# New order inside an attention tile, and ternary weights rounded by ScalarE, clipped by VectorE, written by ScalarE

### Which function is being tuned?

```python
x = x + rwkv6(layernorm(x))
x = x + ffn(layernorm(x))

# rwkv6: xw, xr, xk, xv are mixes of x and the row before it
r = sigmoid(xr @ W_r.T); k = xk @ W_k.T; v = xv @ W_v.T
w = -softplus(-(xw @ W_w.T)) - 0.0001
def step(s, rkvw):                        # per head of 64
    bonus = exp(u + k_t)[..., :, None] * v_t[..., None, :]
    o_t = einsum('bhi,bhij->bhj', r_t, s + bonus)
    s = exp(w_t)[..., None] * s + k_t[..., :, None] * v_t[..., None, :]
o = (o - mean(o)) * rsqrt(var(o) + EPS) * ln_w + ln_b
return (o * r) @ W_o.T

# ffn, INNER = 4096
weight_quant(w): scale = 1 / clip(mean(abs(w)), 1e-5)
                 clip(round(w * scale), -1, 1) / scale
act_quant(x):    scale = 127 / clip(max(abs(x)), 1e-5)
                 clip(round(x * scale), -128, 127) / scale
gate = silu(bitlinear(x, w_gate)); up = bitlinear(x, w_up)
return bitlinear(gate * up, w_down)
```

### Which lines change?

State and masks: the first state of a tile (`state(m, 0)`), the score matmuls (`front`) and both masks are moved from the start of `part_a` into `part_b` of the tile before. In `part_b` the v matmuls and their evacuations are spread between the k pairs, the b matmuls come one pair later, and the four output units use banks 0, 1, 5 and 7 instead of 0 and 1 in turn. Waits are adapted to the banks.

Quantisation: ScalarE computes w/scale + 12582912 in place (which rounds), VectorE clips it in place to 12582912 ± 1, and ScalarE subtracts 12582912 and writes fp8. GpSimd only issues the transfers. There are five staging buffers instead of four, and `neg` is gone.

```diff
-NSTG = 4
-NNEG = 2
+NSTG = 5
+O_BANK = [0, 1, 5, 7]
+DLAG = 1
...
 # GpSimd
-            def cut(i):
-                staged(8 + NCHUNK + i)
-                if i >= NNEG:
-                    gp.wait_ge(v_q8, i - NNEG + 1)
-                gp.tensor_scalar(neg[i % NNEG][:], stg[i % NSTG][:],
-                                 wsc[:, 3 + i // 32:4 + i // 32], None, ALU.is_lt
-                                 ).then_inc(g_neg, 1)
...
 # ScalarE
+            def q_chunk(n):
+                if qn[1] >= qnt_count(n):
+                    return
+                i = qn[0]
+                j = 8 + NCHUNK + i
+                if i == 0:
+                    sc.wait_ge(v_thr, 1)
+                sc.wait_ge(q_stg[j % NSTG], 16 * (j // NSTG + 1))
+                sc.activation(stg[j % NSTG][:], stg[j % NSTG][:], AF.Identity, bias=big_c,
+                              scale=wsc[:, i // 32:i // 32 + 1]).then_inc(s_rw, 1)
+                if i >= LAG:
+                    q_put(i - LAG)
+                qn[0] += 1
+                qn[1] += 1
+            def q_put(i):
+                sc.wait_ge(v_rw, i + 1)
+                if i >= 2:
+                    sc.wait_ge(q_q8[i % 2], 16 * (i // 2))
+                sc.activation(q8[i % 2][:], stg[(8 + NCHUNK + i) % NSTG][:], AF.Identity,
+                              bias=nbig_c, saturate=False).then_inc(s_q8, 1)
...
             def part_b(n):
                 m = n + 1
                 if m < NT:
+                    decay(m, 0)
+                    decay(m, 1)
+                    r_fin(m, 1)
                     for p in range(4):
-                        decay(m, 2 * p)
-                        decay(m, 2 * p + 1)
-                        if p == 0:
-                            r_fin(m, 1)
                         ek(m, p)
+                        if p < 3:
+                            decay(m, 2 * p + 2)
+                            decay(m, 2 * p + 3)
+                        if n >= 0:
+                            v_evac(m, p)
                         sum_chunk(n)
-                    for u in range(4):
-                        v_evac(m, u)
+                        q_chunk(n)
...
+                    q_chunk(n)
                     if m + 2 < NT:
                         ln_rstd(m + 2)
                         ln_apply(m + 2)
+                    for i in range(4):
+                        q_chunk(n)
...
 # VectorE
-                v.wait_ge(g_neg, i + 1)
-                if i >= 2:
-                    v.wait_ge(q_q8[i % 2], 16 * (i // 2))
-                v.scalar_tensor_tensor(q8[i % 2][:], stg[i % NSTG][:], wsc[:, i // 32:i // 32 + 1],
-                                       neg[i % NNEG][:], ALU.is_gt, ALU.subtract, saturate=False
-                                       ).then_inc(v_q8, 1)
+                v.wait_ge(s_rw, i + 1)
+                w = stg[(8 + NCHUNK + i) % NSTG][:]
+                v.tensor_scalar(w, w, BIG - 1.0, BIG + 1.0, ALU.max, ALU.min).then_inc(v_rw, 1)
...
 # VectorE, part_a
-                state(n, 0)
-                mask(n, 0)
                 for c in range(4):
-                    if c == 1:
-                        mask(n, 1)
...
 # VectorE, part_b
                     factors()
+                    state(m, 0)
                     b_copy(m)
+                    mask(m, 0)
...
                         o_add(n, u)
+                        if u == 1 and m < NT:
+                            mask(m, 1)
...
 # TensorE, o_unit
-                if u >= 2:
-                    t.wait_ge(v_x1, 4 * n + u - 1)
...
-                    i = t.matmul(bank(u % 2), on[:, kc, g * 128:(g + 1) * 128],
+                    i = t.matmul(bank(O_BANK[u]), on[:, kc, g * 128:(g + 1) * 128],
...
 # TensorE, part_a
-                front(n, 0)
...
-                    if c == 0:
-                        front(n, 1)
...
 # TensorE, part_b
                     for p in range(4):
                         k_pair(m, p)
+                        if p >= 2:
+                            b_pair(m, p - 2)
                         if p < 3:
                             args(m, 2 * p + 2)
                             args(m, 2 * p + 3)
-                        if p >= 1:
-                            b_pair(m, p - 1)
-                    v_unit(m, 0)
+                        if n >= 0:
+                            v_unit(m, p)
+                    b_pair(m, 2)
...
+                    front(m, 0)
                     b_pair(m, 3)
-                    for u in range(1, 4):
-                        v_unit(m, u)
                 if n >= 0:
                     for u in range(4):
                         o_unit(n, u)
+                        if u == 1 and m < NT:
+                            front(m, 1)
```

More of the change, by code:

```diff
@@ L23 @@
 RND = 1536.0
+BIG = 12582912.0
+O_BANK = [0, 1, 5, 7]
 C4 = float(np.exp(1e-4))
@@ L61, in build @@
         lnw, lnb, eps_c, c4_c = [cf[:, 298 + i:299 + i] for i in range(4)]
-        one_c = cf[:, 0:1]
+        one_c, big_c, nbig_c = cf[:, 0:1], cf[:, 302:303], cf[:, 303:304]
         ident, bones = cb[:, 0:128], cb[:, 128:256]
@@ L78, in build @@
             stg = [A("stg%d" % i, [128, 1024], F32) for i in range(NSTG)]
-            neg = [A("neg%d" % i, [128, 1024], BF16) for i in range(NNEG)]
             q8 = [A("q8_%d" % i, [128, 1024], F8) for i in range(2)]
@@ L154, in build @@
         v_wv, v_abs, v_acc, v_thr, v_q8 = [S("v_" + k) for k in ("wv", "abs", "acc", "thr", "q8")]
-        v_vb, g_neg = S("v_vb"), S("g_neg")
+        v_vb, v_rw, s_rw, s_q8 = [S(k) for k in ("v_vb", "v_rw", "s_rw", "s_q8")]
         p_w, p_r, p_args, p_k, p_b, p_v, p_o, p_sc, p_kv, p_far, p_av, p_var, p_wsum = [
@@ L315, in stage @@
                 gp.dma_start(out=stg[j % NSTG][:], in_=src).then_inc(q_stg[j % NSTG], 16)
-            def staged(j):
-                gp.wait_ge(q_stg[j % NSTG], 16 * (j // NSTG + 1))
             def sum_free(i):
@@ L326, in sum_free, with refill @@
                     gp.wait_ge(s_abs, i // 2 + 1)
-            def cut(i):
-                staged(8 + NCHUNK + i)
-                if i >= NNEG:
-                    gp.wait_ge(v_q8, i - NNEG + 1)
-                gp.tensor_scalar(neg[i % NNEG][:], stg[i % NSTG][:],
-                                 wsc[:, 3 + i // 32:4 + i // 32], None, ALU.is_lt
-                                 ).then_inc(g_neg, 1)
+            def refill(i):
+                if i + NSTG < NCHUNK:
+                    gp.wait_ge(s_q8, i + 1)
+                    stage(8 + NCHUNK + i + NSTG, chunk_src(i + NSTG))
             def put(i):
-                gp.wait_ge(v_q8, i + 1)
+                gp.wait_ge(s_q8, i + 1)
                 gp.dma_start(out=chunk_dst(i), in_=q8[i % 2][:]).then_inc(q_q8[i % 2], 16)
-                if i + NSTG < NCHUNK:
-                    stage(8 + NCHUNK + i + NSTG, chunk_src(i + NSTG))
             gp.dma_start(out=W["w"][:], in_=wide(wf_h["w"])).then_inc(q_W["w"], 16)
@@ L358, in _ @@
                         stage(8 + NCHUNK + i, chunk_src(i))
-                    gp.wait_ge(v_thr, 1)
                 a = sum(QNT_TILES[:max(n - Q0, 0)])
                 for i in range(a, a + qnt_count(n)):
-                    cut(i)
                     if i >= LAG:
                         put(i - LAG)
+                        refill(i - LAG)
                 if n + 1 == Q0 + len(QNT_TILES):
@@ L367, in _ @@
                         put(i)
+                        refill(i)
         @blk.scalar
         def _(sc):
-            sums = [0]
+            sums, qn = [0], [0, 0]
             def sum_chunk(n):
@@ L376, in sum_chunk @@
                 if i in sum_range(n):
-                    sc.wait_ge(q_stg[i % NSTG], 16 * ((8 + i) // NSTG + 1))
-                    sc.activation(stg[i % NSTG][:], stg[i % NSTG][:], AF.Abs,
+                    sc.wait_ge(q_stg[(8 + i) % NSTG], 16 * ((8 + i) // NSTG + 1))
+                    sc.activation(stg[(8 + i) % NSTG][:], stg[(8 + i) % NSTG][:], AF.Abs,
                                   accum_out=acc[:, i:i + 1]).then_inc(s_abs, 1)
                     sums[0] += 2
+            def q_chunk(n):
[18 more added lines that the diff above has]
+                              bias=nbig_c, saturate=False).then_inc(s_q8, 1)
             def ln_rstd(m):
@@ L495, in part_a @@
                         (ln2, h_apply)[c % 2](c // 2)
+                    if c >= 1:
+                        q_chunk(n)
                 rs(n, 3)
@@ L500, in part_b @@
                 if m < NT:
+                    decay(m, 0)
+                    decay(m, 1)
+                    r_fin(m, 1)
                     for p in range(4):
-                        decay(m, 2 * p)
-                        decay(m, 2 * p + 1)
-                        if p == 0:
-                            r_fin(m, 1)
                         ek(m, p)
-                        sum_chunk(n)
-                    for u in range(4):
-                        v_evac(m, u)
+                        if p < 3:
[3 more added lines that the diff above has]
```

(83 more changed lines are left out.)

### What did one profiled run look like?

The page is one execution under the profiler, slowest core; times in us unless marked ns, Lnnn a source line. Parts: engine busy times, 40 slices in busy tenths (PEclk is TensorE's granted clock), DMA queues, the critical chain, the costliest instruction groups (busy, mean ns, idle before and its releaser), DMA issues.

```text
span 2581.8 us, 42959 instructions; the slowest of 8 cores (2564.4 to 2581.8 us)
## 1 busy us (share of the span) xinstructions
PE 2218.9 (86%) x15635; PEld 1175.5 (46%) x15746; DVE 1577.2 (61%) x2645; ACT 854.8 (33%) x1438; POOL 452.9 (18%) x400
## 2 busy tenths in 40 slices
PE   2588888887777777874999999999999999999998
PEld 1355555555444444552444444444444444444443
DVE  4677777777878788774545454545555454545552
ACT  2255555554443334441212122221212122221210
POOL 0011111104667676662000000000000000000000
PEclk9788988889989889986999999999999999999999
DMA  9865555654565664449122312121222312121221
GB/s 176 161 180 180 170 158 172 172 164 120 165 170 165 175 181 138 146 134 299 38 62 53 70 41 70 42 70 43 68 55 59 70 42 70 42 70 41 70 50 49
DMA packets 300766, 284.05 MB, mean 110 GB/s; under 512 B 240912, under 2 KB 245264, under 8 KB 300560
## 3 DMA queue, kind: packets, MB, share of 16 engines
q1 hardware_dynamic: 262992, 155.46, 23.7%
q0 software_dynamic: 37568, 125.85, 17.7%
HBM read 184.79 MB, written 46.14 MB: 89 GB/s over the span
## 4 chain that ended last, share of the span: by engine, by line
PE 65%; DVE 9%; DMA 7%; issue 7%; ACT 4%; DVEq 2%; POOL 2%; SPq 2%; ACTq 1%; another core or an unknown queue 0%; POOLq 0%
PE ps L1193 29%; PE ps L1204 17%; PE ps L945 5%; PE ps L963 4%; DVE mix L642 2%; PE ps L1032 2%; PE ps L1050 2%; DMA x<-x 2%; SPq L264 1%; POOL neg L332 1%; PE ps L1112 1%; DVE vb L688 1%; DVE q L573 1%; DMA stg<-wdt 1%; PE ps L1115 1%
## 5 line engine op out<-in xcount | busy, mean ns | idle before, releaser
L1193 PE MATMUL ps<-wg_s,hqT 128*128 128x512 fp8e4 x2048 | 483.7, 379 | 4.0 <-DVE gu L878 2.0
L1193 PE MATMUL ps<-wu_s,hqT 128*128 128x512 fp8e4 x2048 | 483.8, 379 | 0.0
L533 ACT ACTIVATE sil<-ps,dqg 128x512 f32<-128x512 f32 x256 | 173.9, 686 | 886.1 <-PE ps L1193 885.5
L1204 PE MATMUL ps<-wd_s,gqT 128*128 128x512 fp8e4 x2048 | 448.9, 380 | 7.0 <-DMA gqT<-gqb 7.0
L878 DVE SCALAR_TENSOR_TENSOR gu<-ps,dqu,sil 128x512 f32<-128x512 f32 x256 | 191.9, 750 | 307.9 <-PE ps L1193 227.0
L332 POOL TENSOR_SCALAR neg<-stg,wsc 128x1024 bf16<-128x1024 f32 x96 | 290.2, 3023 | 232.4 <-DVE q L573 175.1
L1204 PEld LDWEIGHTS ps<-wd_s,gqT 128*128 128x128 bf16 x2048 | 200.6, 98 | 250.2 <-issue 9.7
L1193 PEld LDWEIGHTS ps<-wg_s,hqT 128*128 128x128 bf16 x2048 | 199.1, 98 | 249.6 <-issue 12.1
L1193 PEld LDWEIGHTS ps<-wu_s,hqT 128*128 128x128 bf16 x2048 | 200.4, 98 | 241.6
L642 DVE SCALAR_TENSOR_TENSOR mix<-dx,cf_s,xT 128x256 bf16<-128x256 bf16 x512 | 236.5, 515 | 2.9 <-PE ps L945 0.5
L905 DVE SCALAR_TENSOR_TENSOR x<-ps,dqd,x 128x1024 f32<-128x1024 f32 x32 | 41.1, 1284 | 248.1 <-PE ps L1204 248.1
(11 more groups left out here) (109 smaller groups left out, 2737.4 us busy)
## 6 DMA issues: line engine op xcount, KB each, us to landing
stg<-wgt POOLq DMA_DIRECT2D x64, 512.0 KB, 5.3
stg<-wut POOLq DMA_DIRECT2D x64, 512.0 KB, 5.4
stg<-wdt POOLq DMA_DIRECT2D x64, 512.0 KB, 4.9
xin<-x SPq DMA_DIRECT2D x32, 512.0 KB, 6.9
xres<-x SPq DMA_DIRECT2D x32, 512.0 KB, 6.2
x<-xres SPq DMA_DIRECT2D x32, 512.0 KB, 3.3
x<-x SPq DMA_DIRECT2D x32, 512.0 KB, 5.1
out<-x SPq DMA_DIRECT2D x32, 512.0 KB, 3.2
```

Of the source, the lines that this page charges most:

```text
L533: sc.activation(sil[fc % 2][:], bank(fc % 2), AF.Silu, scale=dqg[:, g % 2:g % 2 + 1]).then_inc(s_sil, 1)
L1193: i = t.matmul(bank(b), hqT[g % 2][:, kc, :], w[:, kc, fc * 512:(fc + 1) * 512], start=(kc == 0), stop=(kc == 7))
L1204: i = t.matmul(bank(4 + hf), gqT[:, kc, :], wd[:, kc, hf * 512:(hf + 1) * 512], start=(kc == 0), stop=(kc == 31))
```

### How long did it take before?

| | |
|---|---|
| median of 3 runs | 2579.86 us (2577.45 to 2599.24) |
| the profiled execution | 2583.38 us |
| its span, slowest core | 2581.8 us (cores 2564.4 to 2581.8) |
| TensorE matmul busy | 2218.9 us, 86% |
| VectorE busy | 1577.2 us, 61% |
| ScalarE busy | 854.8 us, 33% |
| GpSimd busy | 452.9 us, 18% |
| stretch from 1267 to 2581 us | TensorE busy 1300.73 us of 1314.00, granted clock 1.00 |

### What was expected?

The prediction took each attention tile as a chain between VectorE and TensorE, with no engine full. From 2580 us it took 75 for reordering and 40 for quantisation, summing to 2465; it predicted 2468 us, between 2425 and 2535.

### Faster or slower?

New time over old: 0.9869, so faster.

The change took 2552.28 us (median of 4 runs) against 2580.2 us, a ratio of 0.9869 with a 95% interval of 0.9827 to 0.9912: 1.3% faster, some 30 us, where 112 were forecast. Medians in this document are of all runs, while ratios leave out executions in a slower state that every kernel now and then falls into (here one of the four, 2664.86 us). The profiled execution took 2547.45 us.

The account below looks back on a forecast made before the run.

Parts of the forecast that it names:

- the sum: Whole kernel: 2580 less 75 us for reordering and 40 us for quantisation, giving 2465 us.
- The order, 75 us forecast: Attention tiles: moving state and mask earlier, filling b waits and separate output banks save about 5 us in some 15 tiles.
- a third to a half of TensorE's waits: Share of TensorE's 18 us of waits a tile counted as won, about 5 us, since VectorE's work is only moved.
- the 18 us of waits a tile: TensorE's waits over about eight tiles: 75.4 us for first state, 39.5 for r·e product, 28.8 for residual add.
- The quantisation, 40 us forecast: Quantising tiles: lighter VectorE pass and quiet GpSimd, against two added ScalarE passes, save 5 us in each of eight tiles.
- 45 us of work: GpSimd's work per quantising tile, said to go with its 3.04 us comparison.
- half of VectorE's win: Quantising tiles: 5 us counted of 10, from 7 us on VectorE's pass and 3 us on its other instructions.
- The way to slower: Quantising tiles: ScalarE queues for VectorE's clip while TensorE needs evacuations; some 82 us a tile, about 2620 us; over 1% slower 0.06.
- the 3 us a tile that had been allowed: Quantising tiles: allowance for VectorE's other instructions running faster with a quiet GpSimd, priced by no row.

### Why was the prediction wrong?

The direction was right and the size about a quarter of what was forecast. The direction is luck in part: the gain needs a staging buffer that the sum did not contain.

**Main cause.** The sum counted the new order and the new quantisation as gains of their own, and neither was one. The new order with the old quantisation and four buffers took 2583.32 us, ratio 1.0011 (0.9999 to 1.0023). The new quantisation in the old order, with five buffers, took 2578.18 and 2588.95 us in its two comparable runs, against 2580.2 before. Both together with four buffers were not faster than the kernel before either: ratio 1.0038 (1.0007 to 1.0069). Only both together with the fifth staging buffer were: 0.9869 (0.9827 to 0.9912). The prediction did not price that buffer. Without it a summing tile takes 65.6 us instead of 64.4 and a quantising one 77.5 instead of 72.8; in three quantising tiles ScalarE then waits 24.4 us for loads of chunks instead of 8.9. With the old order and five buffers the summing tiles, in which nothing else of the change runs, fell from 67.1 to 64.8 us. But the buffer is not the whole gain by itself: without the new order, and with five buffers, a quantising tile takes 76.8 us instead of 72.8.

**The order, 75 us forecast.** The step that failed is counting a third to a half of TensorE's waits for the first state, the r·e product and the residual add as won, in all tiles alike. They ended, but VectorE's program for a tile still ends with the product of v and b, and TensorE needs that in the first chunk of the next tile. Before the change the state was written directly behind that product, in 0.68 us, so that the wait for the state was nearly all VectorE's work up to it; that work stayed, and TensorE now waits for the product. In three quantising tiles 55.0 us of TensorE's waits became 51.2, 27.6 of them for that product. And the 18 us of waits a tile were read in the quantising tiles; in the summing tiles they were some 6 us, so that 5 us there was nearly all of them. The order alone, with the old quantisation and four buffers, gave 1.4 us less in a summing tile and 2.6 us more in a quantising one. Writing the product of v and b ahead of the residual adds took another 3.1 us off the summing tiles of the whole change and brought the ratio to 0.9806 (0.9756 to 0.9856), so its place at the end did hold them.

**The quantisation, 40 us forecast.** What VectorE would win was sized well: 688 ns instead of 1282 for the pass, and 13 us less work in a quantising stretch of 70 us, where 10 were forecast. ScalarE's added work was sized well too: from 30.37 to 54.49 us in that stretch, where 26 more were forecast. (For GpSimd 45 us of work were to go; twelve comparisons of 3.04 us are 36.5, and its work fell by 34.4. The sum did not use it.) The step that failed is counting half of VectorE's win as time. ScalarE's two passes stand in one queue with the evacuations and exponentials for which VectorE and TensorE wait: in three quantising tiles VectorE waited 19.1 us for the exponentials of the k product instead of 4.4, and 4.4 with the new order alone. With the two passes cut to 64 columns a quantising tile took 67.0 us instead of 72.8. So these passes take back 5.7 us of each tile, more than the 5 that were counted as won. Part of that is place, not work: with two of the chunks put ahead of the layer norm's apply, where ScalarE stood idle for 5.48 us, a tile took 70.5 us.

**The way to slower.** The forecast's other side, ScalarE standing in its queue for the clip while TensorE needs its evacuations, with tiles of 82 us, came in part. (Its own terms, 30 us of ScalarE's work, 26 of passes and half of 40 us of idle time, make 76.) The new quantisation in the old order, with five buffers, gave tiles of 76.8 us against 73.8. With the new order and four buffers they were 77.5. The order and five buffers together brought them to 72.8: in this kernel the parts of the change paid only together.

**The end.** Tile 15 took 53.8 us after the change against 50.1 before, and 54 to 55 in every kernel with five buffers, however short tile 14 was. With four it was 39.8 to 50.1. VectorE waited 23.6 us there for the first load of the feed-forward stage, against 4.7 before; with the new quantisation and four buffers it was 15.1, with the order alone 1.3. Why that load comes late with the new quantisation was not tried.

What stays open: whether five buffers alone would have won as much in the quantising tiles of the kernel before, and whether the new quantisation is needed beside the order and five buffers. Neither was tried. The memory for the fifth buffer comes from the two tiles of GpSimd's comparison, which the change removes: two of 1024 two-byte values against one of 1024 four-byte values per partition.

### What carries over to other kernels?

A wait that ends by name is won only if the engine that was waited for has nothing later on its list that the waiter needs as soon: look for the last write of its program before counting the wait as time. Work that is moved to an idle engine costs by its place in that engine's queue as well as by its length, so ask what stands behind each new piece. And where a change alters a buffer count beside its main idea, price the buffer as a term of its own: here nothing was won without it.

### What did the runs show of the hardware that was not expected?

With GpSimd's comparison gone, VectorE's unchanged products got faster by more than the 3 us a tile that had been allowed. From 637 to 1127 us, before:

```profile
L642 DVE SCALAR_TENSOR_TENSOR mix<-dx,cf_s,xT 128x256 bf16<-128x256 bf16 x216 | 110.9, 564 | 1.0
...
L666 DVE TENSOR_TENSOR re<-rr,ek 128x512 bf16<-128x512 f32 x25 | 28.3, 1132 | 0.0
```

and after:

```profile
L668 DVE SCALAR_TENSOR_TENSOR mix<-dx,cf_s,xT 128x256 bf16<-128x256 bf16 x213 | 91.2, 479 | 0.9
...
L692 DVE TENSOR_TENSOR re<-rr,ek 128x512 bf16<-128x512 f32 x28 | 19.1, 682 | 0.0
```

For 32 mixing instructions and 4 of these products a tile that is 32 x 0.085 + 4 x 0.45 = 4.5 us. The trace of the kernel before shows both prices side by side, on its slowest core in this stretch: `re` took 1259 ns on average where a comparison ran beside it (18 of them) and 682 where none did (6), `mix` 692 and 477. A product that reads one operand from PSUM (`kt`) took 683 ns before and 692 after. The Trainium skill, GPSIMD Engine Reference, section Specifications, lists GpSimd's on-chip memory interfaces as shared with VectorE, with contention for VectorE instructions that read two inputs from there. These rows agree with it. Another product with two such inputs (`on`) took 747 ns in both kernels; none of its 25 ran beside a comparison. But `vb`, with two such inputs as well, took 1215 ns beside a comparison (12) and 1214 without (2), which does not agree.

A ScalarE pass over 128x1024 with scale and bias read from memory took 1291 ns on average here (1.23 us in the line at 851.12 us) and the one that writes fp8 1196, against the 1057 ns of the pass from which they had been estimated.
